# Two graph layers on eight cores: the opening reordered, VectorE's round made of fewer instructions, and the second part of the list placed elsewhere

### What does this kernel compute?

```python
def layer0(h, A, h0, y):                 # A: 5000 x 5000, sparse; y: 5000 x 16, one-hot
    adj = A * (y @ y.T)                  # keep the neighbours of the same label
    adj = adj / maximum(sum(abs(adj), axis=1), 1e-12)
    return 0.9 * (adj @ h) + 0.1 * h0

def layer1(h, A, weight, bias):
    return relu(concat([h, A @ h], axis=1) @ weight + bias)

h = maximum(layernorm(x), 0)             # x: 5000 x 128
x = x + layer0(h, adj, h0, y)
h = maximum(layernorm(x), 0)
x = x + layer1(h, adj, weight, bias)
```

### What does the change do?

- Opening: TensorE issues 4 clearing matmuls instead of 24 in two halves around the codes (two more clears follow the codes). The first two own masks come before the code matmuls, and the codes use other banks. ScalarE takes root 0 between the code copies, and counts chunk 3 before root 3. The chunks' homes are permuted (slot 1 now holds chunk 4), and the codes of slots 0 and 1 are given once their chunk has landed. VectorE inverts piece 0 one tile earlier, finishes list part 0 before it measures piece 3. GpSimd issues the first gathers after 7 strips instead of 8.
- The loop's sums: the high and the low part of h now add into the same 128 columns of PSUM, in two matmuls (129 and 128 columns, the same `masked` operand) in the place of one of 257. VectorE's second add falls away. The zeroing of unfilled entries moves from a multiply for each tile to a large bias in ScalarE's square root, prepared once for each part. The check runs in 2 pieces of 2500 instead of 4 of 1250.
- List part 1: its positions are placed behind the first turns, VectorE's tables come ahead of the checks, its matmuls in the second tile (group g = 1) instead of the first.
- End: the verdict's matmul comes ahead of the last products, and the check's summing up before the result.

```diff
     SCALE = 4096.0
     OTHER = OTHER_ROOT ** 2
+    HUGE = 1e30
     ROUND = 1.5 * 2.0 ** 23
...
     CHUNKS = TILES // CHUNK
-    HOMES = ("keep", "slot0", "ring0", "ring1", "ring2", "slot1", "ring0", "ring1")
+    HOMES = ("keep", "slot0", "ring0", "ring1", "slot1", "ring2", "ring0", "ring1")
     RING = 3
-    WARMING = 24
+    WARMING = 4
     MASK_ROWS = 96
...
     NODE_SLOTS = 6
     NODES_IN_X = 4
-    EARLY_STRIPS = 8
+    EARLY_STRIPS = 7
     GROUPS = TILES // SIDE
...
     HALVES = 2
     HALF = N // HALVES
-    PIECES = 4
+    PIECES = 2
     PART = N // PIECES
...
     ZEROS = 64
     LAID = 4
-    CODED_BANKS = (0, 2, 6, 0, 2)
+    CODED_BANKS = (6, 4, 6, 4, 6)
     CODED = N // len(CODED_BANKS)
...
         w = sb("w", [P, 2, F])
         b_row = sb("b_row", [1, F])
-        junk = sb("junk", [P, CHUNK * OWN], F8)
+        junk = sb("junk", [P, 2 * HALF], F8)
         stats = sb("stats", [P, TILES, 6])
...
         column_hot = sb("column_hot", [P, REST, 3, WIDEST], BF16)
         listed = sb("listed", [P, LISTED])
-        filled = sb("filled", [P, LISTED])
+        unfilled = sb("unfilled", [P, LISTED])
         index = sb("index", [P, LISTED], U32)
...
         numbered = sem("numbered")
         codes_ready = sem("codes_ready")
+        biases_ready = sem("biases_ready")
         x_loaded = [sem(f"x_loaded{k}") for k in range(X_PIECES)]
...
                             tiles = slice(k * PIECE, (k + 1) * PIECE)
                             sp.dma_start(x_all[:, tiles, :], x_nodes[:, tiles, :]).then_inc(x_loaded[k], 16)
-                    if c == HOMES.index("slot1") + 1:
+                    if c == CHUNKS - 2:
                         sp.dma_start(x1[:, 0:OWN_TILES, :], h0_own).then_inc(h0_loaded, 16)
...
                 def make_codes(r):
-                    if r >= 3:
-                        pe.wait_ge(coded, r - 2)
+                    if r >= 2:
+                        pe.wait_ge(coded, r - 1)
                     for a in range(2):
...
                 def make_own_mask(t):
-                    if t < 2:
-                        pe.wait_ge(coded, len(CODED_BANKS) - 1 + t)
                     if t >= 2:
...
                     lo, hi, _ = PARTS[k]
+                    pe.wait_ge(coded, len(CODED_BANKS))
                     pe.wait_ge(needed, k + 1)
...
                     last.then_inc(gathered_list, 1)
+                def clear(k, stop):
+
+                    nc.tensor.matmul(bank(4 + k).rearrange("p (a n) -> p a n", n=ZEROS), ones16[:, :],
+                                     code_weights[:, 0:ZEROS].unsqueeze(1).to_broadcast([P, BANK // ZEROS, ZEROS]), start=True,
+                                     stop=stop)
+
                 for again in range(WARMING):
-                    if again == WARMING // 2:
-
-                        pe.wait_ge(labels_cleared, 2)
-                        pe.wait_ge(weights_ready, WEIGHTS)
-                        pe.wait_ge(yt_loaded, 16)
-                        for r in range(len(CODED_BANKS)):
-                            make_codes(r)
-                        make_own_mask(0)
-                        make_own_mask(1)
-                    nc.tensor.matmul(bank(4 + again % 2).rearrange("p (a n) -> p a n", n=ZEROS), ones16[:, :],
-                                     code_weights[:, 0:ZEROS].unsqueeze(1).to_broadcast([P, BANK // ZEROS, ZEROS]), start=True,
-                                     stop=again < WARMING - 2)
+                    clear(again % 2, True)
+                pe.wait_ge(labels_cleared, 2)
+                pe.wait_ge(yt_loaded, 16)
+                make_own_mask(0)
+                make_own_mask(1)
+                pe.wait_ge(weights_ready, WEIGHTS)
+                for r in range(len(CODED_BANKS)):
+                    make_codes(r)
+
+                pe.wait_ge(coded, len(CODED_BANKS) - 1)
+                for k in range(2):
+                    clear(k, False)
                 sums = 0
...
                         number_part(0)
-                place_part(1)
-
                 def turn_moving(g):
...
                     for b in range(SIDE):
                         j = q * SIDE + b
-                        last = nc.tensor.matmul(sum_ps[g % 2][:, 0:SUM], masked[0:ROWS, n % MASKED, b * G:b * G + P],
-                                                first[0:ROWS, j, :], start=j == 0, stop=j == TILES - 1)
+                        for width, cols in ((F + 1, slice(F, SUM)), (F, slice(0, F))):
+                            last = nc.tensor.matmul(sum_ps[g % 2][:, 0:width], masked[0:ROWS, n % MASKED, b * G:b * G + P],
+                                                    first[0:ROWS, j, cols], start=j == 0 and width > F,
+                                                    stop=j == TILES - 1 and width == F)
                     last.then_inc(summed, 1)
...
                         emit[kind](k)
                         emitted += 1
+                    if n == -1:
+                        place_part(1)
                     if n < 0:
                         continue
                     g, q = divmod(n, GROUPS)
                     add_up(n)
-                    if g == 0 and q == 8:
+                    if g == 1 and q == 1:
                         list_part(1)
...
                     nc.tensor.matmul(product_ps[a][0:ROWS, 0:F], ones[0:1, 0:ROWS], b_row[0:1, :], start=False, stop=False)
                 support_tile(LISTED - 1)
+                pe.wait_ge(bad_ready, 1)
+                nc.tensor.matmul(verdict_ps, bad[:, 7:8], ones[:, 0:1],
+                                 start=True, stop=True).then_inc(bad_summed, 1)
                 for a in range(OWN_TILES):
                     if a in (0, 2):
                         pe.wait_ge(support_copied, 1 + a // 2)
                     nc.tensor.matmul(product_ps[a][0:ROWS, 0:F], support_t[:, a * ROWS:(a + 1) * ROWS],
                                      w[:, 1, :], start=False, stop=True).then_inc(product, 1)
-                pe.wait_ge(bad_ready, 1)
-                nc.tensor.matmul(verdict_ps, bad[:, 7:8], ones[:, 0:1],
-                                 start=True, stop=True).then_inc(bad_summed, 1)
...
                         act.wait_ge(own_counted, c)
-                    nc.scalar.activation(junk[0:ROWS, :], chunk(c)[0:ROWS, :].bitcast(U32), ACT.Sign,
+                    nc.scalar.activation(junk[0:ROWS, 0:CHUNK * OWN], chunk(c)[0:ROWS, :].bitcast(U32), ACT.Sign,
                                          accum_out=some_own[0:ROWS, c:c + 1], saturate=False).then_inc(own_counted, 1)
...
                     if k == SLOTS - 1:
                         act.wait_ge(coded, len(CODED_BANKS))
+                    else:
+                        wait_chunk(act, HOMES.index(f"slot{k}"))
                     act.dma_start(raw[G:P, k, :], raw[CODES_AT:BEYOND, SLOTS - 1, :]).then_inc(code_in[k], 16)
                 def rectify_piece(k):
                     for s in range(k * PIECE // SIDE, (k + 1) * PIECE // SIDE):
                         rectify(s)
-                for r, at in enumerate(CODED_BANKS):
-
+                def keep_codes(r):
+
+                    at = CODED_BANKS[r]
                     act.wait_ge(codes_made, r + 1)
                     nc.scalar.activation(
                         raw[CODES_AT:BEYOND, SLOTS - 1, r * CODED:(r + 1) * CODED].rearrange("p (a n) -> p a n", a=2),
                         psum[CODES_AT:BEYOND, at * BANK:(at + 2) * BANK].rearrange("p (a n) -> p a n", a=2)[:, :, 0:CODED // 2],
                         ACT.Copy).then_inc(coded, 1)
+
+                for r in range(3):
+                    keep_codes(r)
                 root(0)
+                for r in range(3, len(CODED_BANKS)):
+                    keep_codes(r)
                 rectify_piece(0)
...
                 root(2)
                 rectify_piece(2)
+                count_own(3)
+                give_codes(1)
                 root(3)
-                count_own(3)
                 rectify_piece(3)
                 count_own(4)
                 for c in range(5, CHUNKS):
                     count_own(c)
-                    if c == HOMES.index("slot1"):
-                        give_codes(1)
...
                 def root_tile(g):
                     act.wait_ge(tile_varied, g + 1)
-                    nc.scalar.activation(spread[0:G, 0:1], moments[0:G, 1:2], ACT.Sqrt, bias=eps[0:G],
+                    act.wait_ge(biases_ready, part_of(g) + 1)
+                    nc.scalar.activation(spread[0:G, 0:1], moments[0:G, 1:2], ACT.Sqrt, bias=unfilled[0:G, g:g + 1],
                                          scale=1.0 / SCALE ** 2).then_inc(tile_rooted, 1)
...
                         if g == 0 and q == 8:
                             rectify_own()
-                        if q == 6 and g > 0:
+                        if q == (8 if g == 1 else 6) and g > 0:
                             root_tile(g - 1)
...
```

(39 more changed lines are left out.)

### Where does the old version spend its time?

One profiled execution on the slowest core, in us unless ns is written; L12 is line 12 of the kernel. 1 busy time (PEld: TensorE's weight loads), 2 busy tenths in 40 slices (PEclk: granted clock), 3 DMA queues, 4 the chain that ended last, 5 costly groups with the idle time before them and its releaser, 6 DMA issues.

```text
span 223.8 us, 5378 instructions; the slowest of 8 cores (218.3 to 223.8 us)
## 1 busy us (share of the span) xinstructions
PE 193.7 (87%) x1964; PEld 155.1 (69%) x1964; DVE 186.2 (83%) x531; ACT 146.7 (66%) x303; POOL 98.1 (44%) x114
## 2 busy tenths in 40 slices
PE   0969498969999996969999999997999969999860
PEld 0313266858889785857888988886888848898540
DVE  3512989997999599999699999999999999857970
ACT  2087369677991294564888987884887667897110
POOL 8104447086875820745355655562555432000100
PEclk9985769758999887699999999999999979999966
DMA  6999999972999999987969999999999997200010
GB/s 146 348 303 328 315 341 324 242 312 45 323 269 330 318 310 343 332 327 259 356 207 345 302 308 318 353 333 316 353 309 339 315 346 261 101 3 1 0 48 17
DMA packets 8050, 58.46 MB, mean 261 GB/s; under 512 B 1409, under 2 KB 1666, under 8 KB 3507
## 3 DMA queue, kind: packets, MB, share of 16 engines
q0 software_dynamic: 5520, 40.73, 54.2%
q1 hardware_dynamic: 2482, 17.18, 23.9%
q10 hardware_dynamic: 18, 0.18, 0.4%
HBM read 62.01 MB, written 0.33 MB: 279 GB/s over the span
## 4 chain that ended last, share of the span: by engine, by line
DVE 37%; PE 27%; issue 16%; POOL 6%; ACT 5%; DMA 4%; POOLq 0%; ACTq 0%; DVEq 0%
DVE junk L890 13%; PE psum L514 9%; PE psum L498 5%; PE psum L459 5%; DMA raw<-raw 4%; DVE masked_own L775 3%; PE psum L522 3%; DVE stats L758 3%; DVE row_hot L820 2%; ACT raw L628 2%; PE psum L407 2%; DVE x L918 2%; PE psum L444 1%; DVE stats L923 1%; ACT junk L611 1%
## 5 line engine op out<-in xcount | busy, mean ns | idle before, releaser
L514 PE MATMUL psum<-first,masked 125*128 125x257 f16 x600 | 95.3, 282 | 0.3
L671 ACT ACTIVATE masked<-psum 125x500 fp8e4<-125x500 f32 x150 | 81.0, 590 | 18.3 <-PE psum L498 16.7
L890 DVE SCALAR_TENSOR_TENSOR junk<-raw 125x1250 fp8e4<-125x1250 f32 x60 | 89.5, 1507 | 0.1
L498 PE MATMUL psum<-moving,raw 128*128 128x125 bf16 x600 | 59.3, 223 | 5.5 <-ACT moving L665 3.6
L514 PEld LDWEIGHTS psum<-first,masked 125*128 125x128 fp8e4 x600 | 53.9, 101 | 7.3 <-ACT masked L671 2.0
L498 PEld LDWEIGHTS psum<-moving,raw 128*128 128x128 bf16 x600 | 47.7, 103 | 12.9 <-ACT moving L665 4.6
L1128 POOL DMA_INDIRECT raw<-adj_rows,half_index x30 | 33.7, 1122 | 44.2 <-PE psum L498 30.2
L418 PE MATMUL psum<-first,masked_own 125*128 125x128 f16 (+1 forms) x400 | 32.6, 240 | 0.0
L418 PEld LDWEIGHTS psum<-first,masked_own 125*128 125x128 fp8e4 x400 | 28.4, 109 | 4.4 <-issue 0.8
L1144 POOL TENSOR_TENSOR second<-wide,second 125x128 f16<-125x128 f32 x15 | 11.2, 746 | 34.3 <-ACT second L687 31.1
L407 PE MATMUL psum<-raw 96*128 96x512 bf16 (+1 forms) x80 | 19.6, 334 | 6.9 <-DVE masked_own L775 5.5
(11 more groups left out here) (146 smaller groups left out, 215.0 us busy)
## 6 DMA issues: line engine op xcount, KB each, us to landing
ring<-at_own SPq DMA_DIRECT2D x5, 1562.5 KB, 21.8
raw<-at_own SPq DMA_DIRECT2D x2, 1562.5 KB, 29.7
x_all<-x_nodes SPq DMA_DIRECT2D x4, 640.0 KB, 18.7
at_keep<-at_own SPq DMA_DIRECT2D x1, 1562.5 KB, 11.6
raw<-y_t SPq DMA_DIRECT2D x1, 625.0 KB, 6.2
raw<-adj_rows,half_index POOLq DMA_INDIRECT x30, 12.3
x<-h_own SPq DMA_DIRECT2D x1, 320.0 KB, 42.0
ring<-y_nodes SPq DMA_DIRECT2D x1, 320.0 KB, 11.9
```

Of the source, the lines that this page charges most:

```text
L498: last = nc.tensor.matmul(bank_of("group", n)[0:m, b * G:(b + 1) * G], raw16[:, g % SLOTS, j * ROWS:j * ROWS + m], moving[:, g % 2, :], st ...
L514: last = nc.tensor.matmul(sum_ps[g % 2][:, 0:SUM], masked[0:ROWS, n % MASKED, b * G:b * G + P], first[0:ROWS, j, :], start=j == 0, stop=j ...
L671: nc.scalar.activation(masked[0:ROWS, n % MASKED, 0:GROUP], bank_of("group", n)[0:ROWS, 0:GROUP], ACT.Relu, saturate=False).then_inc(maske ...
L890: nc.vector.scalar_tensor_tensor(out=junk[0:G, k % 2 * PART:(k % 2 + 1) * PART], in0=entries, scalar=1.0, in1=entries, op0=ALU.is_equal, o ...
```

### How long did it take before?

| | |
|---|---|
| time, median of 3 runs | 227.58 us (227.06 to 228.2) |
| profiled execution, its own time | 225.54 us |
| span of its slowest core | 223.8 us (cores: 218.3 to 223.8) |
| PE, DVE, ACT, POOL busy | 193.7, 186.2, 146.7, 98.1 us |
| clock granted to TensorE, mean of that core | 0.899 |
| first and last sum of the loop (line 514) | start 76.87, end 207.08 us |
| own codes copied into slot 1 (DMA raw<-raw) in the chain of waits | 59.29 us, for 9.33 us |
| four sums of 257 columns (line 514) in the loop, from one to the next in the chain of waits | 0.45 us |
| list part 1's 28 matmuls (line 444); own rows' second layer, 20 matmuls (line 522) | 3.18 us; 2.81 us |
| VectorE's rounds from 143.71 us and from 168.55 us, which hold the two extra checks (lines 947 and 936 onward) | 9.14 and 9.98 us |
| gathered by GpSimd's queue | 40.73 MB, for 15 tiles |
| DMA in the 40 slices of the span | up to 356 GB/s |

### Did it help?

The edit cost 4.0% of the run time.

The changed kernel is slower: 235.3 us median (234.65 to 236.48) against 227.3 us for the kernel before on the same chip, a ratio of 1.040 with a 95% interval of 1.035 to 1.045.

A forecast was written before the change was run, and what follows sets the result against it. VectorE's 7.85 us round was taken to bound the loop, TensorE at 7.8 us after the change; gains of 5 us (opening), 4 (loop) and 1 (end) sum to 10 us, giving 218 us, between 213.5 and 223.5.

The forecast's parts named there:

- VectorE's round of 7.85 us: In the loop, one VectorE round from check to check was said to set the pace, TensorE close behind at 7.42 us.
- The paired sums: In the loop, two matmuls replace one of 257 columns; 40 pairs were to add about 0.4 us a tile.
- The feared 12 us for 600 weight loads: In the loop, 20 ns left open of each extra weight load would add 12 us, making about 230 us.
- The loop: 15 tiles at 7.8 us, 117, plus list part 1, own rows' second layer and waits: 126 us, 4 us less.
- the stop for list part 1: In the loop, a stop VectorE would no longer impose, named with two long checks as source of the gain.
- The shorter round: In the loop, VectorE's round was to lose about 0.8 us, leaving some 7.05 us, with TensorE then pacing at 7.8 us.
- The opening: Up to the first listed sum: VectorE's mask wait goes, codes copy starts earlier, TensorE's stretch stays full; 5 us gained.
- the wait for the mask at 22.22 us: In the opening, VectorE's wait of 4.09 us for a mask behind twelve clears was to go.
- The end: The kernel's end was to gain 1 us.
- The other side: The whole kernel turning out slower, through unhidden weight loads (about 230 us) or gathers holding the loop (about 221); slower 0.07.
- weight loads left open: In the loop, 600 extra weight loads not hidden, 20 ns each: 12 us more, about 230 us.
- a rate of 348 GB/s needed by the gathers: In the loop, 2.7 MB in 7.8 us, near the best slice's 356 GB/s, might hold the loop: about 221 us.

### Why was the prediction wrong?

**The main cause.** The change lost 8.0 us (235.3 for 227.3) by where it put work, not by what it added. Three parts do it together: the first gathers issued ahead of the last chunk of A's columns for the core's own rows; the second part of the list of neighbours (list part 1) moved behind, so that its tables on VectorE stand ahead of the inversion for the own rows and of a check, and its matmuls in the second of the 15 listed tiles; and checks of 2500 elements instead of 1250. With the three put back, and all else of the change kept, the kernel took 225.7 us, against 228.7 us for the kernel before on that chip, and the mean span of its cores fell from 228.9 to 220.1 us. Each put back alone brought little: 233.9 us with the list's place undone, 235.9 with short checks, 233.4 with later gathers. The list's place and the short checks together brought 229.2 us. That they hide one another since all of them delay the first tiles, so that who removes one meets the next, is my reading; the other two pairs weren't tried.

**What bounds the kernel before** was said to be VectorE's round of 7.85 us, with TensorE at 7.42 us. What was measured agrees. From the own rows' second layer, in the third tile, to the last sum are about 12.7 rounds, and with the 1.3 and 2.1 us that the two longer rounds add they make an estimate of 103 us, where 103.6 were measured. The kernel before with 6.0 MB fewer gathered (34.77 instead of 40.73 MB) took 225.7 us against 226.8, ratio 0.994 (0.986 to 1.002), so transfers didn't hold it.

**The paired sums** were put at 0.4 us a tile, from 61 ns each in the own sums. That term was mis-sized: a tile without a wait takes 7.47 us, 0.05 us more. Eight sums follow one another in 0.46 us where four wide ones took 0.45. The feared 12 us for 600 weight loads did not appear either.

**The loop** over the 15 listed tiles was to take 126 us, among it 3 us of waits, because VectorE would no longer impose its checks and the stop for list part 1. This step failed. The loop took 134.5 us on the mean of the cores (76.8 to 211.3), 128.2 before. The stop for the list wasn't removed but moved and made longer: from the first sum to the own rows' second layer 28.8 us passed instead of 24.6. ScalarE waits 2.99 us for an inversion that now stands behind tables of 3.80 us, TensorE 4.63 us for ScalarE, and VectorE 5.35 us for the list's matmuls. Behind its wait of 4.63 us and a later one of 3.41 us TensorE is also granted only the lower of its two clock levels: 0.54 from 89.6 to 92.8 us and 0.50 from 105.3 to 108.0, and from 80 to 120 us 0.86 on the mean of the cores, where it was 0.93 before. With the list's place undone this stage took 24.0 us (clock 0.92), though the loop began 2.5 us later there; with the short checks as well 22.3 us (0.94). I had summed VectorE's work without following which short instruction of it another engine waits for.

**The shorter round bought nothing in the rest of the loop.** I took the work off VectorE as time, down to TensorE's pace. From the own rows' second layer to the last sum it was 103.6 us before, 105.7 after, and 103.7 to 106.5 in every variant of the changed kernel but the one with the opening undone, 108.0. Two waits stand side by side there. One is GpSimd: on the slowest core with the long check its gathers of A's rows take 1.81 us on the mean instead of 1.12, and TensorE waited 5.3 us for its subtractions. The Trainium skill has the reason in SBUF — State Buffer, section Who interferes with whom: a VectorE instruction with two SBUF inputs holds off a GpSimd instruction that reads SBUF, as both come through one shared read interface. The runs agree: with a check of one tensor input, of the same length (2.76 us), the gathers took 1.01 us and the kernel 230.8 instead of 235.3 us. That is the most that any single edit gave back, though from two executions; checks of half the length, still with two inputs, gave back nothing. The other wait is the landing of the gathered rows, for which TensorE waits 3.2 to 5.4 us from 120 to 205 us on the slowest cores of the four kernels in which GpSimd is quicker (one-input check; short checks alone, with the list's place undone, and with all three parts undone). With fewer bytes but the long check the changed kernel took 234.1 us. What holds this stretch once GpSimd is quick wasn't tried: the rate of the transfers and the time at which they start are both open.

**The opening** was to give 5 us, with TensorE's stretch of masks and sums staying full. The first half came true: the wait for the mask at 22.22 us went. With the whole opening undone the kernel took 237.8 us, but from one execution only; with only the gathers put behind the last chunk it took 233.4 us on the same chip. The second half did not come true: the stretch ran dry, as the last own chunk took 19.31 us behind gathers issued at 44.51 us. The first sum came at 76.8 us, 0.9 later than before. With one number put back, so that the gathers follow the chunk, it came at 74.6 us. In all six profiled kernels with the early gathers it stood between 76.8 and 80.3 us, and in the two without them and with the new opening at 74.0 and 74.6.

**The end** was to give 1 us and gave none: from the last sum to the end of the span, 17.2 us on the mean of the cores before and 17.3 after.

**The other side** was named twice: weight loads left open (230 us), which didn't happen, and a rate of 348 GB/s needed by the gathers (221 us). The gathers did cost time, but by their order and by GpSimd's time for them; their rate isn't what held the changed kernel, as 6.0 MB fewer changed it by 1 us.

### What carries over to other kernels?

When work is taken from the engine that sets the pace, list for each other engine which of its short results it waits for, and keep long instructions from getting in front of those; engines that work in order pass such a wait on in full. A transfer that can start earlier also goes ahead of another: ask which one the next stage needs last. When several changes are made at once, undo them together as well as one by one, since waits on the same stretch hide each other; and if a quantity follows the time in all traces (here the bytes moved), still change it by itself before calling it the cause.

### What did the runs show of the hardware?

GpSimd's indirect gathers and its tensor instructions are held up by VectorE's check with two SBUF inputs until it ends: the gather begun at 134.74 us beside a check from 134.65 to 137.39 us ended at 138.27, so 0.88 us after the check, about its own length. The check in turn took 3.53 instead of 2.74 us where GpSimd's subtraction had begun first: it ran from 99.67 to 101.07 us, the check from 100.17. With one tensor input and an accumulated output, 2500 elements took the same 2.76 us, and the 30 gathers took 1.01 us on the mean and 1.27 at most.

Matmuls of 129 and 128 columns, each with a weight load of its own, take together what one of 257 takes: 0.46 us for eight against 0.45 us for four, at the full granted clock of 1.00 (from 114 to 120 us on the changed kernel's slowest core, from 115 to 120 us on that of the kernel before).

After waits of 4.63 and 3.41 us TensorE's granted clock was 0.54 and 0.50 for the next 3 us, and its work took longer: the 20 matmuls of the own rows' second layer took 3.96 us at a granted clock of 0.73, where they took 2.97 us in the kernel before at 1.00.
